# Two-layer gated cross-attention: score tiles in groups of four, the query projection in front of the second value group, out-bias and row normalisation moved

**Profile.** One profiled execution on the slowest core, in us unless ns is written; L12 is line 12 of the kernel. 1 busy time (PEld: TensorE's weight loads), 2 busy tenths in 40 slices (PEclk: granted clock), 3 DMA queues, 4 the chain that ended last, 5 costly groups with the idle time before them and its releaser, 6 DMA issues.

```text
span 805.2 us, 12273 instructions
## 1 busy us (share of the span) xinstructions
PE 629.6 (78%) x3279; PEld 360.2 (45%) x3279; DVE 543.8 (68%) x1843; ACT 420.8 (52%) x941; POOL 356.8 (44%) x427
## 2 busy tenths in 40 slices
PE   4699999987675479987789999984957677677672
PEld 3244444444643257866234554432523334343341
DVE  2748888766777873132637767655349999999993
ACT  2556666642344301213556666541687777767762
POOL 2402222212577767765703322122005766766764
PEclk9989999999888779998989999998989999999995
DMA  8600000000000001110000000000000000010101
GB/s 302 247 1 1 1 1 1 1 1 1 1 1 1 0 14 54 52 54 26 14 1 1 1 1 1 1 1 0 0 0 1 0 31 21 0 53 0 52 0 53
DMA packets 15525, 20.04 MB, mean 25 GB/s; under 512 B 2246, under 2 KB 13810, under 8 KB 15222
## 3 DMA queue, kind: packets, MB, share of 16 engines
q1 hardware_dynamic: 11524, 16.14, 5.8%
q0 software_dynamic: 3072, 2.13, 1.0%
q10 hardware_dynamic: 882, 1.20, 0.4%
HBM read 16.28 MB, written 9.45 MB: 32 GB/s over the span
## 4 chain that ended last, share of the span: by engine, by line
PE 46%; issue 17%; POOL 16%; DVE 11%; ACT 5%; DMA 2%; POOLq 1%; ACTq 0%; DVEq 0%; SPq 0%
PE bank L1449 7%; PE bank L1376 6%; POOL arena L495 5%; PE bank L1415 5%; PE bank L1434 4%; PE bank L1437 3%; POOL x L488 3%; POOL arena L502 3%; PE bank L1387 3%; POOL big L450 2%; PE bank L1521 2%; PE bank L1370 2%; PE bank L1509 2%; PE bank L1663 2%; PE bank L1611 2%
## 5 line engine op out<-in xcount | busy, mean ns | idle before, releaser
L1218 DVE MAX8 arena<-arena 128x8 f32<-128x256 f32 x256 | 95.5, 415 | 14.8 <-ACT arena L764 8.6
L1222 DVE MATCH_REPLACE8 arena<-arena 128x256 f32<-128x256 f32 x256 | 102.8, 409 | 0.0
L889 DVE TENSOR_REDUCE max<-bank 128x8 bf16<-128x512 f32 x128 | 81.5, 679 | 17.1 <-PE bank L1387 16.6
L1449 PE MATMUL bank<-kvqo,arena 128*128 128x256 f32 x256 | 68.4, 397 | 6.7 <-DVE arena L899 6.7
L495 POOL TENSOR_TENSOR arena<-arena 128x512 f32<-128x512 f32 x32 | 40.7, 1271 | 68.5 <-ACT arena L784 68.5
L1376 PE MATMUL bank<-arena,kvqo 128*128 128x512 f32 x128 | 60.7, 599 | 1.3 <-ACT arena L592 1.3
L616 ACT ACTIVATE arena<-bank 128x512 f32<-128x512 f32 x64 | 34.7, 595 | 43.4 <-PE bank L1418 32.3
L385 POOL TENSOR_SCALAR var_eps<-mean_var 128x4 f32<-128x4 f32 x16 | 3.7, 231 | 120.0 <-DVE mean_var L880 119.8
L1705 PE MATMUL bank<-gate_all,arena 128*128 128x256 f32 x128 | 43.7, 472 | 15.1 <-ACT arena L777 15.1
L429 POOL TENSOR_SCALAR arena<-big,logit 128x1024 bf16<-128x1024 f32 x16 | 45.2, 2842 | 22.1 <-PE bank L1531 12.7
L1449 PEld LDWEIGHTS bank<-kvqo,arena 128*128 128x128 f32 x256 | 44.5, 194 | 21.6 <-issue 14.2
(11 more groups left out here) (246 smaller groups left out, 1588.6 us busy)
## 6 DMA issues: line engine op xcount, KB each, us to landing
out<-x SPq DMA_DIRECT2D x4, 1024.0 KB, 4.4
x<-in_x SPq DMA_DIRECT2D x1, 3072.0 KB, 20.3
heavy_w<-in_heavy_w SPq DMA_DIRECT2D x1, 2048.0 KB, 11.5
arena<-rows_in SPq DMA_DIRECT2D x4, 257.0 KB, 2.8
x<-in_x SPq DMA_DIRECT2D x2, 512.0 KB, 8.3
kvqo<-in_kvqo SPq DMA_DIRECT2D x2, 512.0 KB, 9.3
kvqo<-in_kvqo SPq DMA_DIRECT2D x1, 1024.0 KB, 13.4
rows_out<-arena SPq DMA_DIRECT2D x4, 256.0 KB, 2.2
```

Source lines behind the costliest of these rows:

```text
L889: dve.tensor_reduce(max16[:, t, :, 2 * m:2 * m + 2], mid[j % 2][:, :].rearrange("p (i r k) -> p i r k", i=4, r=2), AX_X, ALU.max).then_inc ...
L1218: dve.max(top8[:, r, br, :], cols).then_inc(top_step, 1)
L1222: dve.match_replace(cols, top8[:, r, br, :], cols, FOUND).then_inc(top_step, 1)
L1449: pe.matmul(out, yT[:, m, t * P:(t + 1) * P], Wo[l][:, m, :], start=(i == 0 and m == 0), stop=False, skip_group_check=True)
```

**Old kernel.**

| | before |
|---|---|
| median of 3 runs | 810.17 us (810.12 to 815.19) |
| the profiled execution | 807.02 us, span 805.2 us, mean granted clock 0.92 |
| TensorE busy | 629.6 us, 78% of the span |
| VectorE / ScalarE / GpSimd busy | 543.8 / 420.8 / 356.8 us |
| attention of layer 0 and layer 1 | about 36 to 197 us and 409 to 552 us of the span |

**Reference program.**

```python
x = x + tanh(g_xattn[0]) * xattn0(layernorm(x), ctx)   # softmax(q k^T / 4, causal) v Wo^T + bo
x = x + tanh(g_ffn[0])   * ffn0(layernorm(x))          # light MLP + routed heavy MLP on 256 rows of each batch
x = x + tanh(g_xattn[1]) * xattn1(layernorm(x), ctx)   # the same with q, k, v biases, no mask
x = x + tanh(g_ffn[1])   * ffn1(layernorm(x))          # batch-normed gates, softmax, top 32 of 256, two branches
```

**Change tried.** The four banks S0, S1, M0, M1 are used as one set of four: a step scores four head pairs together, twice, and the row-maximum scores go through the same four banks between the two groups, behind the exponentials that empty them. Both halves of the next query projection and the transpose of the maxima stand in front of the second value group; before, one half stood on each side of it. The denominators are summed before the weighted values. The out-projection's bias is no longer a matmul with ones but an add on GpSimd to x (add_out_bias), ahead of the projection's own add. The rows normalised for the next stage are written by GpSimd (scale_rows) instead of VectorE, except the gate layer's last chunk. The router's logits use the first reciprocal root alone. The last chunk's statistics are taken in two halves, and layer 1's values come behind the last logits.

```diff
+        quad = [S0, S1, M0, M1]
...
+            def scale_rows(c, mean, scale, ready):
+                for t in range(CHUNK_TILES):
+                    ins = pool.tensor_scalar(normed[:, ds(c * 4 + t, 1), 0:DIM]..., x[:, ds(c * 4 + t, 1), :]...,
+                                             mean[:, t:t + 1], scale[:, t:t + 1], ALU.add, ALU.mult)
+                ins.then_inc(ready, 1)
...
+            def add_out_bias(s, c):
+                pool.wait_ge(s["h_ready"], c + 1)
+                rows = x[:, ds(c * 4, 4), :]
+                pool.tensor_tensor(rows, rows, out_bias[:, :].unsqueeze(1).to_broadcast([P, CHUNK_TILES, DIM]),
+                                   ALU.add).then_inc(s["biased"], 1)
...
             # ScalarE, chunk_step
-                for p in range(PAIRS):
+                for p in range(4):
                     exp(s, c, p)
-                    if p == 3 and ahead:
-                        normalize(s, c * 4 + 8, c + 2)
-                    if p == 5 and ahead:
-                        evac_hT(s, c + 2)
-                    if p == 5:
-                        inverse(s, step, c, 0)
                 if ahead:
-                    evac_q(s, l, c + 2, e, 0)
+                    normalize(s, c * 4 + 8, c + 2)
+                inverse(s, step, c, 0)
+                if ahead:
+                    evac_hT(s, c + 2)
+                for p in range(4, PAIRS):
+                    exp(s, c, p)
+                for m in range(KH):
+                    if ahead:
+                        evac_q(s, l, c + 2, e, m)
                 if nxt:
                     evac_maxT(s, c + 1)
                 inverse(s, step, c, 1)
-                if ahead:
-                    evac_q(s, l, c + 2, e, 1)
...
             # VectorE, chunk_step
-                for p in range(0, PAIRS, 2):
+                if before:
+                    add_to_x(s, c - 1, 0)
+                for j in range(8):
                     if nxt:
-                        row_max(s, c + 1, p)
-                        row_max(s, c + 1, p + 1)
...
+                        row_max(s, c + 1, j)
+                    if j == 3 and before:
+                        add_to_x(s, c - 1, 1)
+                divide(s, c, 0)
...
             # TensorE
             def max_scores(s, l, n, first, b, j):
-                if j >= 2:
-                    pe.wait_ge(s["max_done"], n * 8 + (j - 1))
+                if j >= 4:
+                    pe.wait_ge(s["max_done"], n * 8 + (j - 3))
+                elif n:
+                    pe.wait_ge(s["s_exp"], n * 8 - 8 + (j + 1) + FIRST)
...
-            def scores(s, l, c, e, b, p):
+            def scores(s, l, c, e, b, m, nxt):
+                if m == 0:
                     pe.wait_ge(s["maxT_sb"], c + 1)
+                    if c:
+                        pe.wait_ge(s["s_exp"], c * 8 + FIRST)
+                elif nxt:
+                    pe.wait_ge(s["max_done"], (c + 1) * 8 + 8)
...
-                quarter = [slice(32 * (q % 4), 32 * (q % 4) + 32) for q in (p, p + 1)]
+                quarter = [slice(32 * i, 32 * i + 32) for i in range(4)]
...
             def project_out(s, l, c, g):
-                    mm = pe.matmul(out, ones16[:, :], bias3[:, l, :], start=False, stop=(i == 1),
-                                   skip_group_check=True)
...
             def chunk_step(s, l, c, e, b, ahead, nxt):
-                for p in range(0, PAIRS, 2):
-                    scores(s, l, c, e, b, p)
-                    if p < 4 and c:
-                        project_out(s, l, c - 1, p // 2)
-                    if p == 4 and ahead:
-                        transpose_h(s, c + 2)
+                scores(s, l, c, e, b, 0, nxt)
+                for g in range(2):
+                    if c:
+                        project_out(s, l, c - 1, g)
                     if nxt:
-                        for j in (p, p + 1):
+                        for j in range(4 * g, 4 * g + 4):
                             max_scores(s, l, c + 1, e == 1, b + 1 if e == 1 else b, j)
-                    if p == 4:
-                        weigh_values(s, c, b, 0)
+                weigh_values(s, c, b, 0)
                 if ahead:
-                    project_q(s, l, c + 2, 0)
-                weigh_values(s, c, b, 1)
+                    transpose_h(s, c + 2)
+                scores(s, l, c, e, b, 1, nxt)
+                for m in range(KH):
+                    if ahead:
+                        project_q(s, l, c + 2, m)
                 if nxt:
                     transpose_max(s, c + 1)
-                if ahead:
-                    project_q(s, l, c + 2, 1)
+                weigh_values(s, c, b, 1)
```

More of the change, by code:

```diff
@@ L124, in build @@
         v_bias, bias1 = sb("v_bias", [P, DIM]), sb("bias1", [P, DIM])
-        BO0, BO1, B2_LIGHT, B2_HEAVY, SO_B, SI_B = range(6)
-        bias_gates = sb("bias_gates", [3, 1])
-        bias3 = sb("bias3", [P, 6, DIM], BF16)
+        B2_LIGHT, B2_HEAVY, SO_B, SI_B = range(4)
+        bias3 = sb("bias3", [P, 4, DIM], BF16)
+        out_bias = sb("out_bias", [P, DIM])
         arena = sb("arena", [P, 10240])
@@ L156, in build @@
                     [kvqo[0][:, i * 512:(i + 1) * 512] for i in range(4)])
-        bias_rows = at(YT, 256)[0:6, :]
-        bias_piece = [at(YT + 256 + 128 * k, 128).bitcast(BF16)[0:6, :] for k in range(3)]
+        bias_rows = at(YT, 256)[0:4, :]
+        bias_piece = [at(YT + 256 + 128 * k, 128).bitcast(BF16)[0:4, :] for k in range(3)]
         larger16 = [at(DEN + i * 512, 512).bitcast(BF16) for i in range(4)]
@@ L276, in build @@
         compared, counted = [sem("compared_pool"), sem("compared_dve")], sem("counted")
-        cross_in, cross_ps, cross_diag, cross_out = (sem(n) for n in ("cross_in", "cross_ps", "cross_diag", "cross_out"))
+        cross_in, cross_out = sem("cross_in"), sem("cross_out")
         sum_ready, log_ready, args_ready, exps_ready = (sem(n) for n in ("sum_ready", "log_ready", "args_ready", "exps_ready"))
@@ L404, in row_scales @@
                 plain(pool)
-                v = [route_var[:, i, :] for i in range(6)]
+                v = [route_var[:, i, :] for i in range(7)]
                 step.did(pool.tensor_scalar(v[0], route_mv[:, :, 1], LN_EPS, None, ALU.add))
                 step.settle()
-                step.did(pool.tensor_tensor(v[1], v[0], minus_half[:, :], ALU.pow))
-                step.settle()
+                pool.tensor_tensor(v[1], v[0], minus_half[:, :], ALU.pow).then_inc(scale_ready, 1)
+                pool.wait_ge(scale_ready, c * 2 + 1)
+                step.did(pool.tensor_scalar(v[6], route_mv[:, :, 0], -1.0, None, ALU.mult))
                 step.did(pool.tensor_tensor(v[2], v[1], v[1], ALU.mult))
@@ L419, in row_scales, with gate_out_bias @@
                 pool.tensor_tensor(row_scale[:, :], v[5], v[1], ALU.mult).then_inc(scale_ready, 1)
-                pool.tensor_tensor(row_norm[:, ds(c * 4, 4)], v[5], v[4], ALU.mult).then_inc(scale_ready, 1)
+                pool.wait_ge(scale_ready, c * 2 + 2)
+                scale_rows(c, v[6], row_scale, normed_ready)
+            def gate_out_bias(l):
+                pool.wait_ge(out_bias_in, 16 * (l + 1))
+                pool.wait_ge(gates_ready, 1)
+                step.did(pool.tensor_scalar(out_bias[:, :], out_bias[:, :], gates[:, 2 * l:2 * l + 1], None, ALU.mult))
+                step.settle()
+            def add_out_bias(s, c):
[3 more added lines that the diff above has]
+                                   ALU.add).then_inc(s["biased"], 1)
             def route_rows():
@@ L506, in gate_scales @@
             def gate_scales(c):
+                last = isinstance(c, int) and c == CHUNKS - 1
                 pool.wait_ge(G["stats"], c + 1)
@@ L510, in gate_scales @@
                 step.did(pool.tensor_scalar(route_var[:, 0, :], route_mv[:, :, 1], LN_EPS, None, ALU.add))
+                if not last:
+                    step.did(pool.tensor_scalar(route_var[:, 6, :], route_mv[:, :, 0], -1.0, None, ALU.mult))
                 step.settle()
                 pool.tensor_tensor(row_scale[:, :], route_var[:, 0, :], minus_half[:, :], ALU.pow).then_inc(G["rstd_ready"], 1)
+                if not last:
+                    pool.wait_ge(G["rstd_ready"], c + 1)
+                    scale_rows(c, route_var[:, 6, :], row_scale, G["h_ready"])
                 pool.wait_ge(G["h_ready"], c + 1)
@@ L527, in _ @@
                     keys16(s, range(1, BATCH))
+                gate_out_bias(l)
+                for c in range(2):
+                    add_out_bias(s, c)
                 row_rstd(s, 3)
-                with pool.Fori(1, CHUNKS - 2) as c:
-                    step.enter(c - 1, 3 + (6 if l == 0 else 1))
+                for c in range(1, CHUNKS - 2):
                     row_rstd(s, c + 3)
+                    add_out_bias(s, c + 1)
                     scales = row_scales if l == 0 else gate_scales
                     scales(c - 1)
-                    step.leave(CHUNKS - 3)
```

(110 more changed lines are left out.)

45 lines of the change are left out of this document (24 added, 21 removed).

**Effect.** Run time went down by 4.0%.

The changed kernel takes 779.32 us (median; 776.29 to 783.89), the kernel before 812.48 us in the same comparison (810.12 to 815.19): a ratio of 0.960, with a 95% interval of 0.953 to 0.967. It is faster by 4%. Single runs of the changed kernel lie up to 8 us apart, so a difference of a few us between kernels is read from the traces.

The account below looks back on a forecast made before the run. TensorE bounds the attention steps at 19.4 us; its work falls to 17.2, a new wait makes 18.1: 1.3 us less, 21 us over sixteen, plus 1 to 2 us at layer 0's end. Forecast 788 us, range 770 to 805.

Parts of the forecast that it names:

- TensorE is the limit: Sixteen attention steps: TensorE busy 19.4 us a step, VectorE 14.7, ScalarE 12.6; removed work counts in full until a new wait.
- The scores: Attention steps: four score tiles at once need about 0.38 us for 0.48, last stage 0.2 for 0.46; saves 1.3 us a step.
- The bias matmul: Attention out-projections: each bias matmul takes 0.22 us of TensorE's stream, four in a step, so removal saves 0.9 us a step.
- The shared banks: Second score group waits for eight maxima, ending 10.5 us into the step; 7.5 us follow, making 18.1 us, not 17.2.
- The end of layer 0: VectorE loses 1.4 us of normalisation a step, on the path at layer 0's end: 1 to 2 us more gained.
- GpSimd has only 5 us a step: Attention steps: GpSimd gains work but has only 5 us a step before the change; no cost was put on it.
- The way to the other side: Costlier handovers between exponentials, maxima and scores, or TensorE's clock falling in gaps: step 20.1 us, 821 us; slower by over 1% 0.07.

**Why the prediction came out as it did.**

The main cause of the 4% is that four score tiles, each on its own quarter of TensorE's rows, go side by side where two went before. With everything else of the change kept and the four separated again into two pairs, by a narrow matmul of zeros on all 128 rows or the causal mask's own matmul, the kernel took 802.1 us, a ratio of 0.991 to the kernel before; with them together the ratio was 0.960. So about 3.1 of the 4.0 per cent, some 25 us, hang on this; at most 3 us of them are the narrow matmuls themselves. With the old bias's matmul put back as well it took 810.2 us, no different from the kernel before. So TensorE's shorter stream accounts for about the whole net gain. The rest of the change is not without effect: in that run it ended layer 0's attention 6.3 us earlier than the kernel before and lost 10.4 us from there to the gate layer. Some 5 of these came at the end of layer 1, where the granted clock fell to 0.57 to 0.62 in two stretches and stayed at 1.00 in the kernel before up to 550 us.

Point by point:

- **TensorE is the limit, so work taken from it counts until a wait takes its place.** This held. It was busy 19.16 of 19.16 us of a layer-1 step, and 16.58 of 17.67 after. The 2.6 us saved became 1.5 us, and 1.1 us of new idle time stand against it. In layer 0 a step shrank by some 2 us.
- **The scores: 1.3 us a step.** This term was too small. It rested on the loads of four tiles standing in a row, 0.38 us a stage. The trace shows 0.19 us for four loads, the time of two, so a stage takes 0.23 us for four tiles. Separating the pairs again adds 2.3 us to TensorE's busy time of 16.6, of which 0.24 us are the two narrow matmuls that keep them apart, so the term is about 2.1 us. The Trainium skill, TensorEngine Tiling (Array Packing), section Key Properties, says that different tiles can load weights and multiply in parallel. The trace agrees, with four loads in 0.19 us.
- **The bias matmul: 0.9 us a step.** This term was too large. It was read as the distance between two weight loads, 0.22 us, but the bias's load ran ahead of its matmul, and that spacing is not the matmul's own cost: in these rows of the kernel before, its load stands at 439.57 and the next load at 439.79, when the bias matmul itself only starts. From this start to the next matmul it is 0.10 us:

```profile
439.57 0.10 PEld L1451 LDWEIGHTS bank<-bias,ones 128*128 128x128 bf16 x1
439.79 0.30 PEld L1449 LDWEIGHTS bank<-kvqo,arena 128*128 128x128 f32 x2
...
439.79 0.27 PE L1451 MATMUL bank<-bias,ones 128*128 128x256 bf16 x1
439.89 1.03 PE L1449 MATMUL bank<-kvqo,arena 128*128 128x256 f32 x4
```

  A matmul of that size put back into the changed kernel cost 0.37 us of TensorE's time a step and made a step of layer 1 longer by 0.21 us; the kernel took 781.4 us, the same within the intervals. Put into the kernel with the pairs apart, whose step has 0.4 us of idle time instead of 1.1, it made a layer-1 step longer by 0.23 us, the same price. There the kernel went from 802.1 to 810.2 us, but about 5 us of that came at the end of layer 1, behind these steps, where the granted clock fell. So, by the steps, taking the bias out is worth some 3 to 5 us in all. The two wrong terms nearly cancelled, which is luck: 2.2 us predicted (1.3 and 0.9), 2.6 measured (about 2.1 and 0.4, the rest the order).
- **The shared banks: the maxima make a new wait, 0.9 us a step in all.** The size was near (1.1 us in layer 1, 0.6 to 0.7 in layer 0), the place was not. The forecast let the maxima end 10.5 us into the step and TensorE wait for them. They ended after 10.0 us, but TensorE had other work until 10.6 us, and the second score group started without a wait, with 7.0 us to follow instead of 7.5. In a layer-1 step TensorE waits 0.60 us for the division ahead of the out-projection and 0.22 us for the second residual add ahead of the values.
- **The end of layer 0: 1 to 2 us more, since VectorE no longer normalises there.** The size held, its cause is not shown alone. From layer 0's last residual add to the spreading of the logits it took 11.7 us before (196.47 to 208.20) and 9.5 us after (178.95 to 188.48); the moved normalisation, the logits' earlier root and layer 1's values behind them all act in this stretch.
- **GpSimd has only 5 us a step, so its new work is free.** Within the steps this held, at 10 us of 17.7. At the start of layer 1 it did not: there the gating of the bias and two adds of 2.3 us each stand ahead of the row statistics that TensorE is waiting for. TensorE's wait grew from 3.8 us before the change to 7.2 us after it. With these adds behind the statistics the kernel took 771.2 us, a ratio of 0.951 to the kernel before. The average of 5 us a step hid it.
- **The way to the other side: longer handovers or a lower clock in the gaps, 821 us.** It did not come in the steps, whose granted clock stayed at 1.00 with 1.1 us of idle time in each. It was seen at the two ends of layer 1. At its start, behind the wait of 7.2 us, the granted clock was 0.50, the lower of the two levels (1.2 GHz), and eight transposes took 1.97 us; they took 1.09 us at a clock of 1.00 (2.4 GHz) in the run where the wait was 1.58 us. This is not new with the change: in the kernel before they took 1.97 us too, behind a wait of 3.8 us. At layer 1's end it is new: behind two waits of 0.8 and 1.0 us the changed kernel's clock was 0.71 to 0.73 on average from 500 to 506 us, and the eight matmuls of the first row below took 1.94 us, where the same piece of the next step took 1.06. The kernel before kept 1.00 in this stage up to 550 us.

```profile
501.75 1.94 PE L1466 MATMUL bank<-big,consts 128*32 128x512 f32 x8 [0.99 <-ACT big L653]
...
515.96 1.06 PE L1466 MATMUL bank<-big,consts 128*32 128x512 f32 x8 [2.15 <-ACT big L653]
```

The query projection's order, which the prediction left without a price, matters a little: with one half put back behind the values the kernel took 787.0 us (ratio 0.971), and a step 0.4 us more. This is TensorE's own busy time, 17.08 against 16.58 us, and no wait. Why the two halves cost more when they stand apart was not settled. It carries little of the gain: in the kernel before, the two halves took 1.81 and 1.87 us of the stream, and the two together take 3.54 us after, 0.14 us less. What the normalisation on GpSimd and the denominators ahead of the values are worth alone was not tried.

The forecast was 788 us and the time 779, inside the range: the steps looked at came out at 17.5 to 17.7 us instead of 18.1, above all through the scores. That it is no further off is in part luck: the steps gained 1.5 to 2.2 us instead of 1.3, and the 5.6 us lost at the start of layer 1, which the forecast put at nothing, took some of that back.

**What to carry to other kernels.**

Price small-row matmuls by how many quarters of the rows are in use at once, not by their count: here two more tiles in a stage cost no TensorE time at all, weight loads included. Price a matmul by the distance between the starts of matmuls, not between weight loads, and judge a saving by what a step gains: here four bias matmuls took 0.37 us of TensorE's time but 0.21 to 0.23 us of a layer-1 step, whether 1.1 or 0.4 us of idle time stood in it. When work moves to an engine with a low average, look at the places where its order stands between a finished input and the engine that waits.

**What the hardware showed that was not expected.**

TensorE ran score tiles of different row quarters side by side even when they were issued one pair after the other, four stages of one pair and then four of the other: the first matmuls of all four tiles stand in one group of 0.52 us, and the step kept 17.66 us. A matmul on all 128 rows between the pairs, even of 32 columns and 0.19 us, undid that: the second pair then started 0.12 us after it and 1.25 us after the first pair, and the step took 19.3 us. So what stands between tiles in the stream, and not their order among themselves, decided whether they overlapped here.
